# A quarter of the mask term kept directly behind the AND, ahead of the head's sums

## The chip, the core and the metric

One core of one Trainium2 chip runs the whole program. Its engines are TensorE (PE, with its weight loads as PEld), VectorE (DVE), ScalarE (ACT), GpSimd (POOL) and SyncE (SP), each with an instruction stream of its own that runs in the order written; semaphores tie them together. The metric is the device time of one execution in microseconds (us), lower is better.

## The reference

Eight graphs of 1024 nodes with 128 features go through a layer norm, a ReLU, a graph attention layer with 8 heads of 16 features, a second layer norm, an ELU, and a residual. Cut to what matters:

```python
h = maximum(layernorm(x), 0)
Wh = (h @ W).reshape(B, N, H, HEAD_DIM)
s1, s2 = einsum('bnhd,d->bnh', Wh, a1), einsum('bnhd,d->bnh', Wh, a2)
e = s1[:, :, None, :] + s2[:, None, :, :] + edge_emb[adj]
e = where(e > 0, e, 0.2 * e)
e = where((adj == 0)[..., None], -1e9, e)
alpha = softmax(e, axis=2)
out = einsum('bijh,bjhd->bihd', alpha, Wh)
x = x + elu(layernorm(out) * gamma + beta)
```

adj holds 0 and 1 and always has its diagonal.

## The kernel before

The exponential of a leaky ReLU of a sum is split by the sign of that sum. For each head a 0/1 matrix g says where s1 + s2 > 0; the adjacency is a 0/1 matrix mask. The numerator and the denominator of the softmax are then a product with g AND mask (the head's sums, 34 columns) and a product with mask alone for all heads together (the mask term, 136 columns), combined afterwards.

A graph is called a batch here, 0 to 7. Batches 1 to 4 run in a loop whose body holds two; the others are written out. Within a batch every engine walks over 8 slots, one for each head h. What each does in slot h:

- **ACT and POOL** (`gen`, L603 and L376) write g of head h + 2 in tiles of 128x1024; in batches 0 and 7 DVE writes some tiles too (L687). Four buffers of g are in use, so a head's g waits until the head four before it is done on PE.
- **DVE** first ANDs g of head h + 1 with the mask (`mask_g`, L699), then adds up the three parts of head h - 1's product (`sum_parts`, L703), then does the slot's other work: the previous batch's output in pieces (`combine`, `normalise`, `out_stats`, `out_norm`, `out_beta`, `elu_upper`, `elu_lower`) and the next batch's scores, exponents and values (`keep_scores`, `ln_in`, `row_max`, `max_diagonal`, `keep_max`, `shift_scores`, `exponents`, `values`, `split`). Among it, in four slots of the batch, it keeps a quarter q of the mask term: `find_lone` (L709) and `keep_mterm` (two instructions, L718), which read PSUM `mps` and write `summ`.
- **PE** runs head h (`head`, 64 matmuls, L505), which waits for its AND and for the sums of head h - 2; then small products for the next batch; then, behind the heads that `mterm_heads` names, a quarter of the mask term (`mterm`, 48 matmuls, L523).

`mterm_heads` is [2, 3, 5, 6] in batches 1 to 6 and [1, 2, 3, 4] in batches 0 and 7; DVE keeps each quarter in the slot after. `mps` holds one quarter only, so quarter q on PE waits until DVE has kept quarter q - 1:

```python
if q:
    pe.wait_ge(summ_done, b * T + 2 * q)
```

On PE, three steps behind heads 2, 3 and 4 belong to the next batch: `maxima_by_row` (L482), `largest` (L487) and `node_values` (L492). `largest` stands behind quarter 1 in PE's order, and behind `max_diagonal` of DVE; DVE's `keep_max` (L765) in slot 4 waits for it. The exponents that follow it release ACT's `exps` (L628). `mask_out` (L623) of ACT writes the next batch's mask, without which `mask_g` of that batch's head 0 can't run.

SP's loads of `s1bc` and `x_ln` and stores of the output, and POOL's loads of the adjacency, are issued by the same slots' progress; the change issues none of them.

Of the kernel before, what the change touches and what calls it, by code (L numbers as in the profile page):

```python
# [15 lines left out]
def gat_block(nc, x, adj, W, a1, a2, edge_emb, gamma, beta, out):  # L16
# [50 lines left out]
    def at_end(b):  # L67
        return isinstance(b, int) and b in (0, Bn - 1)
# [4 lines left out]
    def mterm_heads(b):  # L73
        return [1, 2, 3, 4] if at_end(b) else [2, 3, 5, 6]
# [7 lines left out]
    def count(tiles, b, h):  # L82

        if isinstance(b, int) and b == 0:
            return sum(tiles(0)[:h + 1])
        return sum(tiles(0)) + (b - 1) * sum(tiles(1)) + sum(tiles(b)[:h + 1])
# [4 lines left out]
    with ctx:  # L91
# [171 lines left out]
        def is_zero(n):  # L263
            return isinstance(n, int) and n == 0
# [409 lines left out]
        def _(dve):  # L674
            v = nc.vector

            def gen(b, p, h):
                n = b * H + h
                first = isinstance(b, int) and b == 0
                if not dve_tiles(b)[h]:  # L680
                    return
                dve.wait_ge(s1bc_ld[h // 2], (b + 1) * 16)
                if not (first and h < NG):
                    dve.wait_ge(acc_done, n - NG + 1)
                settle(dve)
                for j in range(dve_tiles(b)[h]):
                    v.tensor_scalar(g8[:, h % NG, j, :], s1bc[:, h, :], thr[p][:, j, h:h + 1], None,  # L687
                                    ALU.is_gt, saturate=False).then_inc(gen_dve, 1)

            def mask_g(b, p, h):  # L690

                dve.wait_ge(gen_act, count(act_tiles, b, h))
                if not is_zero(count(dve_tiles, b, h)):
                    dve.wait_ge(gen_dve, count(dve_tiles, b, h))
                if not is_zero(count(pool_tiles, b, h)):
                    dve.wait_ge(gen_pool, count(pool_tiles, b, h))
                if h == 0:
                    dve.wait_ge(mask_done, (b + 1) * K)
                v.tensor_tensor(g[:, h % NG, :, :], g[:, h % NG, :, :], mask[p][:, :, :], ALU.bitwise_and).then_inc(g_done, 1)  # L699

            def sum_parts(b, p, h):
                dve.wait_ge(acc_done, b * H + h + 1)
                v.tensor_reduce(sumg[p][:, :, h, :], acc[h % 2][:, :, 0:CP].rearrange("p t (a c) -> p t c a", a=PARTS),  # L703
                                axis=AX.X, op=ALU.add).then_inc(sumg_done, 1)

            def find_lone(b, q):

                dve.wait_ge(mterm_ps, b * (T // 2) + q + 1)
                v.tensor_scalar(lone[:, 2 * q:2 * q + 2], mps[:, :, DH], 0.0, None, ALU.is_equal).then_inc(lone_done, 1)  # L709

            def keep_mterm(b, p, q):

                dve.wait_ge(lone_done, b * (T // 2) + q + 1)
                if q == 0:
                    dve.wait_ge(wsum_done, b + 1)
                for c in range(2):
                    t = 2 * q + c
                    v.scalar_tensor_tensor(summ[p][:, t, :], wsum[p][:, :, :].rearrange("p h c -> p (h c)"), lone[:, t:t + 1],  # L718
                                           mps[:, c, 0:H * V], ALU.mult, ALU.add).then_inc(summ_done, 1)
# [90 lines left out]
            def combine(n, p, h0=0, h1=H):  # L810

                done = pieces_done(n, h0, SUM_CUTS)
                dve.wait_ge(sumg_done, n * H + h1)
                dve.wait_ge(summ_done, (n + 1) * T)
                sg = sumg[p][:, :, h0:h1, :]
                sm = summ[p][:, :, :].rearrange("p t (h c) -> p t h c", c=V)[:, :, h0:h1, :]
                nm = num[:, :, :].rearrange("p (t h) c -> p t h c", t=T)[:, :, h0:h1, :]
                r = rho[p][:, :, h0:h1].rearrange("p t (h a) -> p t h a", a=1).broadcast_to([P, T, h1 - h0, V])
                v.tensor_tensor(nm, sg[:, :, :, 0:V], r, ALU.mult).then_inc(p_rho, 1)  # L819
                v.tensor_tensor(sm, sm, sg[:, :, :, V:C], ALU.subtract).then_inc(p_sub, 1)  # L820

            def add_up(n, p, h0=0, h1=H):
                done = pieces_done(n, h0, SUM_CUTS)
                nm = num[:, :, :].rearrange("p (t h) c -> p t h c", t=T)[:, :, h0:h1, :]
                sm = summ[p][:, :, :].rearrange("p t (h c) -> p t h c", c=V)[:, :, h0:h1, :]
                dve.wait_ge(p_rho, done)
                dve.wait_ge(p_sub, done)
                v.tensor_tensor(nm, nm, sm, ALU.add).then_inc(p_add, 1)

            def normalise(n, h0=0, h1=H):  # L830
                done = pieces_done(n, h0, MEAN_CUTS)
                dve.wait_ge(p_add, n + 1 if h1 - h0 == H else n + len([c for c in SUM_CUTS if c < h1]))
                nm = num[:, :, :].rearrange("p (t h) c -> p t h c", t=T)[:, :, h0:h1, :]
                rd = rden[:, :].rearrange("p (t h) -> p t h", t=T)[:, :, h0:h1]
                v.reciprocal(rd, nm[:, :, :, DH]).then_inc(p_rden, 1)
                dve.wait_ge(p_rden, done)
                v.tensor_tensor(agg[:, :, h0 * DH:h1 * DH].rearrange("p t (h c) -> p t h c", c=DH), nm[:, :, :, 0:DH],  # L837
                                rd.rearrange("p t (h a) -> p t h a", a=1).broadcast_to([P, T, h1 - h0, DH]),
                                ALU.mult).then_inc(p_agg, 1)
# [14 lines left out]
            def out_norm(n):  # L854

                for t in range(T):
                    v.scalar_tensor_tensor(agg[:, t, :], agg[:, t, :], mv2[:, t, 0:1], gam[:, :], ALU.subtract,  # L857
                                           ALU.mult).then_inc(p_gam, 1)
# [67 lines left out]
            def batch(b, p, front, post, ahead):  # L926
                for h in range(H):
                    if h < H - 2:
                        gen(b, p, h + 2)
                    if h < H - 1:  # L930
                        mask_g(b, p, h + 1)
                    elif front:
                        mask_g(b + 1, 1 - p, 0)
                    if h:
                        sum_parts(b, p, h - 1)
                    elif post:
                        sum_parts(b - 1, 1 - p, H - 1)
                    q = mterm_heads(b).index(h - 1) if h - 1 in mterm_heads(b) else None
                    if h == 0 and post:
                        combine(b - 1, 1 - p)  # L940
                        add_up(b - 1, 1 - p)
                    if h == 1 and post:
                        normalise(b - 1)
                        out_stats(b - 1)
                    if h == 2:
                        if front:
                            keep_scores(b + 1, 1 - p)
                        if post:
                            out_norm(b - 1)
                    if h == 3 and ahead:  # L950
                        ln_in(b + 2)
                    if h == 4 and front:
                        keep_max(b + 1)
                        shift_scores(b + 1)
                        exponents(b + 1)
                    if h == 6 and front:
                        split(b + 1, 1 - p, 0)
                    if h == 7 and front:
                        split(b + 1, 1 - p, 1)
                    if q is not None:  # L960
                        find_lone(b, q)
                    if h == 3 and front:
                        row_max(b + 1)
                    if q is not None:
                        keep_mterm(b, p, q)
                    if h == 3 and front:
                        max_diagonal(b + 1)
                    if h == 4 and post:
                        out_beta(b - 1)
                    if h == 5:  # L970
                        if post:
                            elu_upper(b - 1)
                        if front:
                            values(b + 1, 1 - p)
                    if h == 6 and post:
                        elu_lower(b - 1)
                    if not front:
                        pieces(h)

            each_batch(dve, batch)  # L980
            sum_parts(Bn - 1, 1, H - 1)
            pieces(H)
# [23 lines left out]
```

## Time and profile before

| what | value |
|---|---|
| median of 3 runs | 566.3 us (562.35 to 567.02) |
| the profiled execution | 564.48 us |
| its span | 562.5 us |
| mean granted TensorE clock | 0.878 |
| DVE, PE, ACT, POOL busy | 497.5, 414.6, 404.3, 400.4 us |
| batches 0 to 7 (from one first AND to the next) | 60.7, 65.6, 67.7, 65.7, 65.1, 64.8, 59.2 and 72.6 us |

About 41 us of set-up stand ahead of batch 0. The batches' borders in the last line are 41.05, 101.76, 167.32, 235.06, 300.74, 365.86, 430.70 and 489.87 us of the span. A line of a timeline gives start, duration, engine, line of the kernel, operation, tiles and count; in brackets stands how long the engine sat idle before it, and who ended that.

### The profile page before, as it was taken

Reading aid. Unit: us, or ns where it says so; the run is one execution under the profiler, and the core shown is the slowest. Engines: PE = TensorE matmul, PEld = TensorE weight load, DVE = VectorE, ACT = ScalarE, POOL = GpSimd, SP = SyncE. Lnnn points to the kernel's source line nnn. Section 1 sums busy time; section 2 is a strip of 40 time slices with the busy share of each in tenths; the row PEclk is TensorE's granted clock in tenths of the full one; section 3 lists DMA queues with packets and bytes.
Section 4 is the critical chain, followed back from the end, with each engine's and each line's share of the span. In section 5 each row is a group of like instructions: output and inputs, shape, how many; then the busy total and the mean of one; then the engine's idle time right before and its main releaser. Section 6 shows DMA issues by size and latency. Waiting matters only on the chain.

```text
span 562.5 us, 15658 instructions
## 1 busy us (share of the span) xinstructions
PE 414.6 (74%) x6544; PEld 391.4 (70%) x6544; DVE 497.5 (88%) x858; ACT 404.3 (72%) x419; POOL 400.4 (71%) x268
## 2 busy tenths in 40 slices
PE   0758997795969585895959959597768969772960
PEld 0436996695968585885958949586768869762960
DVE  2378976997999989899799989999899999999797
ACT  1396959893879939788397957989397978992300
POOL 5249888785779887665886878788776896996101
PEclk9977999696979879799878979799797989996995
DMA  6767508493132903239032760419222421200012
GB/s 87 191 230 74 208 20 184 45 207 96 66 125 104 164 38 114 79 106 195 7 113 76 186 119 12 151 60 198 77 77 76 153 76 65 90 1 0 2 40 75
DMA packets 14393, 56.05 MB, mean 100 GB/s; under 512 B 1584, under 2 KB 1968, under 8 KB 10224
## 3 DMA queue, kind: packets, MB, share of 16 engines
q1 hardware_dynamic: 12144, 46.62, 22.8%
q0 software_dynamic: 2176, 8.39, 14.8%
q8 instruction: 54, 0.88, 0.6%
q14 instruction: 19, 0.16, 0.1%
HBM read 75.71 MB, written 4.46 MB: 143 GB/s over the span
## 4 chain that ended last, share of the span: by engine, by line
DVE 53%; PE 21%; issue 15%; ACT 6%; DMA 2%; POOL 1%; DVEq 1%; ACTq 0%; POOLq 0%
PE mps L523 10%; DVE g L699 10%; DVE sumg L703 7%; PE acc L505 7%; DVE agg L857 6%; ACT g L603 6%; DVE agg L865 4%; DVE xp L800 3%; DVE xp L803 3%; DMA x_ln<-in_x_dram 2%; DVE xp L791 2%; DVE stats L731 2%; DVE stats L844 2%; DVE agg L837 2%; DVE num L819 1%
## 5 line engine op out<-in xcount | busy, mean ns | idle before, releaser
L376 POOL TENSOR_SCALAR g<-s1bc,bigs 128x1024 uint8<-128x1024 f32 x157 | 319.2, 2033 | 74.6 <-PE acc L505 62.2
L603 ACT ACTIVATE g<-s1bc,bigs 128x1024 fp8e4<-128x1024 f32 x332 | 348.9, 1134 | 15.9 <-issue 15.9
L505 PE MATMUL acc<-xp,g 128*128 128x102 bf16 x4096 | 207.8, 211 | 20.2 <-DVE xp L803 7.8
L505 PEld LDWEIGHTS acc<-xp,g 128*128 128x128 fp8e4 x4096 | 201.8, 98 | 22.9 <-issue 22.5
L523 PE MATMUL mps<-xp,mask 128*128 128x136 bf16 x1536 | 137.8, 260 | 88.3 <-DVE summ L718 84.3
L523 PEld LDWEIGHTS mps<-xp,mask 128*128 128x128 fp8e4 x1536 | 131.9, 112 | 90.4 <-issue 90.4
L699 DVE TENSOR_TENSOR g<-g,mask 128x2048 uint32<-128x2048 uint32 x64 | 148.2, 2316 | 11.8 <-ACT mask L623 4.6
L364 POOL TENSOR_TENSOR rs<-var,minus_half 128x8 f32<-128x8 f32 x16 | 35.5, 2216 | 65.7 <-DVE var L852 32.4
L703 DVE TENSOR_REDUCE sumg<-acc 128x272 f32<-128x816 f32 x64 | 63.7, 996 | 0.0
L628 ACT ACTIVATE bd<-expo 128x128 f32<-128x128 f32 x8 | 2.5, 310 | 58.1 <-DVE expo L781 58.1
L857 DVE SCALAR_TENSOR_TENSOR agg<-agg,mv,gam 128x128 f32<-128x128 f32 x64 | 37.3, 650 | 0.0
L865 DVE SCALAR_TENSOR_TENSOR agg<-agg,rs,bet 128x128 f32<-128x128 f32 x64 | 30.2, 540 | 0.1
L731 DVE BATCH_NORM_STATS2 stats<-x_ln 128x6 f32<-128x128 f32 x64 | 13.1, 273 | 18.2 <-DMA x_ln<-in_x_dram 18.2
L390 POOL TENSOR_SCALAR xn<-x_ln,neg_mean,rs 128x128 f32<-128x128 f32 x64 | 27.9, 449 | 1.4 <-issue 1.2
L608 ACT ACTIVATE hT<-fps 128x1024 f32<-128x1024 f32 x8 | 8.2, 1023 | 25.6 <-PE fps L448 25.6
L439 PEld LDWEIGHTS mps<-pack,adj 128*128 128x128 fp8e4 x512 | 14.2, 97 | 12.6 <-issue 12.1
L791 DVE TENSOR_TENSOR xp<-fps,bd 128x1024 f32<-128x1024 f32 x16 | 19.4, 1214 | 2.7 <-PE fps L492 2.7
L718 DVE SCALAR_TENSOR_TENSOR summ<-wsum,lone,mps 128x136 f32<-128x136 f32 x64 | 19.8, 350 | 0.9
L439 PE MATMUL mps<-pack,adj 128*128 128x32 bf16 x512 | 15.4, 177 | 6.3 <-DVE mask L725 6.3
L448 PE MATMUL fps<-ident,xn 128*128 128x128 f32 x64 | 10.2, 312 | 13.3 <-POOL xn L390 13.3
L800 DVE TENSOR_TENSOR xp<-xp 128x2176 f32<-128x2176 f32 x8 | 19.3, 2418 | 0.0
L803 DVE TENSOR_TENSOR xp<-xp 128x2176 f32<-128x2176 f32 x8 | 19.3, 2412 | 0.0
(75 smaller groups left out, 336.7 us busy)
## 6 DMA issues: line engine op xcount, KB each, us to landing
s1bc<-s_rows SPq DMA_DIRECT2D x32, 1024.0 KB, 5.8
adj<-in_adj_dram POOLq DMA_DIRECT2D x8, 1024.0 KB, 15.3
x_ln<-in_x_dram SPq DMA_DIRECT2D x8, 512.0 KB, 6.3
x_res<-in_x_dram SPq DMA_DIRECT2D x8, 512.0 KB, 3.8
out_dram<-x_res SPq DMA_DIRECT2D x7, 512.0 KB, 3.2
out_dram<-x_res SPq DMA_DIRECT2D x2, 256.0 KB, 2.0
s_rows<-sT SPq DMA_DIRECT2D x8, 32.0 KB
w_sb<-in_L_gnn_W_dram SPq DMA_DIRECT2D x1, 64.0 KB, 3.3
```

The costliest lines, as they stand in the source:

```text
L364: pool.tensor_tensor(rs_[:, :], var_[:, :], minus_half[:, :], ALU.pow).then_inc(done, 1)
L376: pool.tensor_scalar(gu8[:, h % NG, j, :], s1bc[:, h, :], BIG, bigs2[p][:, j, h:h + 1], ALU.mult, ALU.add).then_inc(gen_pool, 1)
L505: last = nc.tensor.matmul(acc[h % 2][:, t, 0:CP].rearrange("p (a c) -> p a c", a=PARTS), g8[:, h % NG, j, t * P:(t + 1) * P], xp16[p][:, j ...
L523: last = nc.tensor.matmul(mps[:, c, 0:H * V].rearrange("p (h c) -> p h c", h=H), mask8[p][:, j, t * P:(t + 1) * P], xp16[p][:, j, :, a, V: ...
L603: nc.scalar.activation(g8[:, h % NG, j, :], s1, ACT.Relu, bias=bigs2[p][:, j, h:h + 1], scale=BIG, saturate=False).then_inc(gen_act, 1)
L699: v.tensor_tensor(g[:, h % NG, :, :], g[:, h % NG, :, :], mask[p][:, :, :], ALU.bitwise_and).then_inc(g_done, 1)
L703: v.tensor_reduce(sumg[p][:, :, h, :], acc[h % 2][:, :, 0:CP].rearrange("p t (a c) -> p t c a", a=PARTS), axis=AX.X, op=ALU.add).then_inc( ...
L791: v.tensor_tensor(q[:, :, c * V:c * V + DH], wh, f.broadcast_to([P, T * H, DH]), ALU.mult).then_inc(values_done, 1)
L800: v.tensor_tensor(w[1], w[0], up[0], ALU.subtract).then_inc(rest1, 1)
L803: v.tensor_tensor(w[2], w[1], up[1], ALU.subtract).then_inc(xp_done, 1)
L857: v.scalar_tensor_tensor(agg[:, t, :], agg[:, t, :], mv2[:, t, 0:1], gam[:, :], ALU.subtract, ALU.mult).then_inc(p_gam, 1)
L865: v.scalar_tensor_tensor(agg[:, t, :], agg[:, t, :], rs2[:, t:t + 1], bet[:, :], ALU.mult, ALU.add).then_inc(p_z, 1)
```

## The change

DVE's keeping of a quarter (`find_lone` and `keep_mterm`) moves from the end of its slot to directly behind `mask_g`, ahead of `sum_parts` and of the slot's other work. In slot 3 of batches 1 to 6 `row_max` stood between `find_lone` and `keep_mterm`, and `max_diagonal` behind them; these two now follow each other. Nothing is added or taken away, and no other engine's code changes.

```diff
                         mask_g(b, p, h + 1)
                     elif front:
                         mask_g(b + 1, 1 - p, 0)
+                    q = mterm_heads(b).index(h - 1) if h - 1 in mterm_heads(b) else None
+                    if q is not None:
+                        find_lone(b, q)
+                        keep_mterm(b, p, q)
                     if h:
                         sum_parts(b, p, h - 1)
                     elif post:
                         sum_parts(b - 1, 1 - p, H - 1)
-                    q = mterm_heads(b).index(h - 1) if h - 1 in mterm_heads(b) else None
                     if h == 0 and post:
                         combine(b - 1, 1 - p)
                         add_up(b - 1, 1 - p)
@@
                     if h == 7 and front:
                         split(b + 1, 1 - p, 1)
-                    if q is not None:
-                        find_lone(b, q)
                     if h == 3 and front:
                         row_max(b + 1)
-                    if q is not None:
-                        keep_mterm(b, p, q)
-                    if h == 3 and front:
                         max_diagonal(b + 1)
```

## Rows read from the trace of the kernel before

**Rows 1.** The page's first part: busy time, share of the span, instructions.

```profile
PE 414.6 (74%) x6544; PEld 391.4 (70%) x6544; DVE 497.5 (88%) x858; ACT 404.3 (72%) x419; POOL 400.4 (71%) x268
```

**Rows 2.** Who waited for whom, whole span: us in total, times, longest us.

```profile
PE mps L523 <- DVE summ L718: 84.3, 13, 10.8
...
ACT bd L628 <- DVE expo L781: 58.1, 8, 10.4
...
DVE m_bc L765 <- PE fps L487: 17.2, 8, 2.9
...
PE acc L505 <- DVE sumg L703: 6.1, 3, 2.5
...
DVE lone L709 <- PE mps L523: 3.6, 2, 2.0
```

**Rows 3.** Timeline of batch 4, slots 3 and 4, DVE and PE.

```profile
328.20 0.99 DVE L703 TENSOR_REDUCE sumg<-acc 128x272 f32<-128x816 f32 x1
...
332.63 2.27 DVE L699 TENSOR_TENSOR g<-g,mask 128x2048 uint32<-128x2048 uint32 x1
332.71 5.10 PE L523 MATMUL mps<-xp,mask 128*128 128x136 bf16 x48 [6.98 <-DVE summ L718]
...
338.16 0.17 DVE L765 COPY m_bc<-fps 128x8 f32<-128x8 f32 x1 [2.34 <-PE fps L487]
...
339.93 0.15 DVE L709 TENSOR_SCALAR lone<-mps 128x2 f32<-128x2 f32 x1
...
340.65 4.87 DVE L865 SCALAR_TENSOR_TENSOR agg<-agg,rs,bet 128x128 f32<-128x128 f32 x8
```

**Rows 4.** DVE's waits of the window 0 to 101.76 (set-up, batch 0).

```profile
DVE m_bc L765 <- PE fps L487: 2.8, 2, 2.2
```

**Rows 5.** Timeline of batch 4, slots 6 and 7, DVE and PE.

```profile
354.37 0.99 DVE L703 TENSOR_REDUCE sumg<-acc 128x272 f32<-128x816 f32 x1
...
358.58 5.60 PE L523 MATMUL mps<-xp,mask 128*128 128x136 bf16 x48 [6.20 <-DVE summ L718]
...
361.89 0.99 DVE L703 TENSOR_REDUCE sumg<-acc 128x272 f32<-128x816 f32 x1
```

**Rows 6.** Timeline of batch 0, slots 2 to 7.

```profile
57.21 3.71 PE L523 MATMUL mps<-xp,mask 128*128 128x136 bf16 x48
59.21 1.00 DVE L703 TENSOR_REDUCE sumg<-acc 128x272 f32<-128x816 f32 x1
...
62.27 2.57 DVE L699 TENSOR_TENSOR g<-g,mask 128x2048 uint32<-128x2048 uint32 x1
63.84 3.71 PE L523 MATMUL mps<-xp,mask 128*128 128x136 bf16 x48
...
74.59 0.17 DVE L765 COPY m_bc<-fps 128x8 f32<-128x8 f32 x1 [2.24 <-PE fps L487]
...
76.56 0.31 ACT L628 ACTIVATE bd<-expo 128x128 f32<-128x128 f32 x1 [5.63 <-DVE expo L781]
...
95.60 2.98 DVE L699 TENSOR_TENSOR g<-g,mask 128x2048 uint32<-128x2048 uint32 x1 [4.62 <-ACT mask L623]
```

**Rows 7.** Timeline of batch 6, slots 3 and 4.

```profile
457.92 0.99 DVE L703 TENSOR_REDUCE sumg<-acc 128x272 f32<-128x816 f32 x1
...
459.85 4.81 PE L523 MATMUL mps<-xp,mask 128*128 128x136 bf16 x48 [4.25 <-DVE summ L718]
...
465.00 0.17 DVE L765 COPY m_bc<-fps 128x8 f32<-128x8 f32 x1 [1.69 <-PE fps L487]
...
466.54 2.18 DVE L865 SCALAR_TENSOR_TENSOR agg<-agg,rs,bet 128x128 f32<-128x128 f32 x8
...
468.15 37.39 POOL L376 TENSOR_SCALAR g<-s1bc,bigs 128x1024 uint8<-128x1024 f32 x13 [4.76 <-PE acc L505]
```

**Rows 8.** Timeline of batch 7, slots 3 and 4.

```profile
516.46 5.30 PE L523 MATMUL mps<-xp,mask 128*128 128x136 bf16 x48 [10.83 <-DVE summ L718]
...
528.39 0.16 DVE L709 TENSOR_SCALAR lone<-mps 128x2 f32<-128x2 f32 x1 [1.99 <-PE mps L523]
```

## What the change should do: the prediction

> **What bounds the kernel now.** I read the page's busy shares first, then the list of waits, then the timeline slot by slot in every batch. DVE is busy 88% of the span, the other engines 71 to 74% [rows 1]. In the batches that have both a batch behind and one ahead of them, DVE stands still for little else than one wait: `keep_max` (L765) waits for PE's `largest`, 17.2 us in 8 waits [rows 2]. So DVE's own instruction stream sets the time there, and only two things move it: DVE's waits, and the length of its instructions. The far larger wait, 84.3 us of PE's mask term for `summ`, which DVE writes when it keeps a quarter [rows 2], is idle time of an engine that doesn't set the end, and is worth nothing in itself. It matters because it causes the other. Batch 4 shows how [rows 3]: quarter 1 of the mask term begins on PE only at 332.71, 6.98 us after PE was free, because DVE keeps quarter 0 last in slot 3. `largest` stands behind quarter 1 in PE's order. DVE reaches `keep_max` and waits 2.34 us, until 338.16.
>
> **What moves, part by part.** A quarter costs DVE 0.72 us (from 339.93 to 340.65 [rows 3]); it costs that in the new place too, so nothing is gained or lost by its work. What changes is what is late.
>
> *Batches 1 to 5.* In slot 3 of batch 4 the AND's work is over when L703 starts, at 328.20 [rows 3]. PE had been free since 332.71 - 6.98 = 325.73, so quarter 0 is computed before that, and DVE can keep it at 328.20 with no wait. It is kept at about 329.0, and quarter 1 can start at 329.2 instead of 332.71: 3.5 us earlier. It lasts 5.10, at most the 5.60 that the slowest quarter took [rows 5], and ends by 334.3 to 334.8, and `largest` by 0.4 later (estimate). DVE's next AND starts at 332.63 as before, since slot 3 only has its order changed, and ends 2.2 us later at 334.83. Then come quarter 1 (0.72, already computed, 0 to 0.5 us ahead) and the sums (0.92, the step to the next start), and `keep_max` is reached at 336.5, over a microsecond after `largest`. The whole wait goes. Its size over batches 1 to 5: 17.2 [rows 2] less 2.8 for set-up and batch 0 [rows 4] less 1.69 for batch 6 [rows 7] = 12.7 us. Against it stands `max_diagonal`, which now follows `row_max` directly; the same kind of dependent pair elsewhere (L709 and L718) costs under 0.1 us, so 0.4 us in five batches. Net -12.3.
>
> What is late next: everything in slot 4 behind `keep_max` moves up, and with it `exps` on ACT. ACT idles 58.1 us for those exponents in 8 waits [rows 2], over 7 us each, so it has room. POOL's gen is held by PE's heads, and these come earlier too. `ln_in` starts 0.72 us later, so POOL's layer norm does too; its result is needed only at the end of the batch. No DMA is issued by the moved steps; SP's loads of the next x_ln wait for that layer norm and have more than half a batch.
>
> *Slots 6 and 7 of the same batches.* PE had been free since 358.58 - 6.20 = 352.38, and the AND ends at 354.37 [rows 5], so quarter 2 is ready. Quarter 3 then starts at about 355.3 and, even at 5.60, ends at 360.9, before the next AND ends at 361.89 [rows 5]. No new wait. PE's head 7 ends some 3 us earlier; this gives nothing on DVE. `split` and with it `xp_done` come 0.72 later in slot 7; PE's head 0, so far held behind the late head 7, has more than that to spare. Zero.
>
> *The sums*, everywhere, come 0.72 us later in their slot. Who waits for them is head h + 1 on PE: 6.1 us in three waits [rows 2], all in batch 7 and in slots without a quarter. Zero.
>
> *Batch 0* has its quarters one slot earlier, and here the new place is too early. In slot 2 the AND ends at 59.21, but quarter 0 started on PE at 57.21 and ends at 60.92 [rows 6]: DVE waits 1.7 us. `sum_parts`, `keep_scores` and the next AND (62.27 before [rows 6]) queue behind it. In slot 3 the AND ends at 62.27 + 1.7 + 2.5 = 66.5, quarter 1 at 63.84 + 3.71 = 67.55: another 1.1. In slot 4 quarter 2 now stands ahead of `keep_max`, 0.72. Against this is the 2.24 us for which `keep_max` waited anyway [rows 6]. Net 1.7 + 1.1 + 0.7 - 2.2 = +1.3, and 0.1 for quarter 2, +1.4. This is not hidden: ACT, idle 5.63 us, starts `exps` at 76.56 when DVE allows it, then runs without a gap until the mask for which DVE waits 4.62 us at 95.60 [rows 6]. So the delay reaches the next batch. Its bounds are 0 (ACT catches up) and 2.8 (no cushion).
>
> *Batch 6* has no `ln_in` in slot 3, so quarter 1 doesn't fit. Kept at 457.92 + 0.8, quarter 1 starts at 458.9 instead of 459.85 and, at 4.81, ends at 463.7 [rows 7]; the AND of slot 4 ends at 462.5; DVE waits 1.2 us for the quarter, then the quarter and the sums: `keep_max` at 465.4 against 465.00, but with 0.72 less behind it. `out_beta` starts at 466.1 instead of 466.54. That is a gain of 0.4. The eight instructions of `out_beta` took 2.18 us while POOL was idle until 468.15 [rows 7], and 4.87 in batch 4 while POOL worked [rows 3]. Head 4, which releases POOL, comes about 0.9 us earlier too, so the second half of `out_beta` falls into POOL's work, +1.2. Bounds: 0 and 2.7, the whole difference. Net +0.8.
>
> The Trainium skill (SBUF — State Buffer, section Who interferes with whom) states that a VectorE instruction with two SBUF inputs and a GpSimd instruction that reads SBUF exclude each other for a whole instruction; the two durations above agree, and by the rule the batch would lose 0.8, by the durations with an idle POOL alone it would win 0.4.
>
> *Batch 7* has two waits of `find_lone` for the mask term, 3.6 us together [rows 2], the second of 1.99 [rows 8]. Quarter 1 waited 10.83 us on PE and started at 516.46 [rows 8], because quarter 0 was kept behind `out_norm` and the sums. Now it is kept some 5.4 us earlier, quarter 1 ends by 516.4, before DVE asks for it; quarters 2 and 3 follow at the pace of PE (a quarter of 3.7 and a head of 3.2), where I leave 0.3 us of wait. -3.3. Nothing else bounds the tail, which is DVE's.
>
> **The sum.** -12.3 + 1.4 + 0.8 - 3.3 = -13.4. The profiled execution took 564.48, so 551.1; its time is 1.8 below the median of 566.3. I say 551.
>
> **Rivals.**
>
> *POOL takes it back, 557 us.* If the shift puts more of DVE's two-input instructions into POOL's work, they lengthen. `out_norm` and `out_beta` lie in POOL's work already in batches 1 to 5, which speaks against; POOL's heads come earlier, which speaks for. Price: about 1.2 us, as in batch 6, in each of five batches, 6. The skill's page above names this as an exclusive lock, and would give this result.
>
> *The quarter isn't ready, 558 us.* If quarter 1 or 3 ends after the AND in batches 1 to 5 (spare 0 to 1 us), the wait only changes its name. It decides from a quarter of over 6 us on; the longest seen was 5.60. Half of the 12.7 would stay: 557 to 558.
>
> *The wait moves to the AND, 566 us.* DVE, no longer held, could find g not written and wait at L699 for ACT or POOL. Then only the losses of batch 0 count: no change. Against it: ACT's and POOL's idle time, and that L699 hardly waits in batches 1 to 6 now.
>
> *The sums are late, 587 us.* If PE's heads waited for `sum_parts`, each of 32 quarters would put its 0.72 us into a loop of DVE and PE: +23, slower. It decides once a head starts as soon as its sums are there. The rows show such waits only three times, none behind a quarter.
>
> **Chances.** The forecast 0.70; POOL 0.12; quarter not ready 0.06; wait moves 0.08; sums late 0.04. About 1% is what a measurement of this kernel can tell from no change: the first three are faster by more (0.88), the fourth is within it (0.08), the last slower (0.04). The range: low, batch 0 free (-1.4), batch 6 without POOL's share (-1.2), and a fifth of what `out_beta` loses to POOL in five batches given back (5 x 2.7 / 5 = 2.7), 551 - 5.3 = 546; high 558, with the first two rivals.
>
> **What would show it.** L765's wait gone in batches 1 to 5 and under 0.2 in batch 6; quarter 1 starting about 1 us behind the AND; new waits of `find_lone` for PE of 1.7 and 1.1 us in batch 0 and about 1.2 in batch 6; those of batch 7 mostly gone; batches 1 to 5 shorter by 2.3 to 2.9 each; PE's wait for `summ` down by 30 to 45 us. The prediction is wrong if L699 or L709 waits in batches 1 to 5, or if DVE's busy time grows by more than 3 us.

## The result, and the profile after

The changed kernel took 549.6 us (median of 4 runs, 548.7 to 551.1), the kernel before 565.2 in the runs beside it: a ratio of 0.973, with an interval of 0.968 to 0.978. That is faster by 2.7%. The profiled execution has a span of 549.2 us against 562.5, so 13.3 less.

First the page's busy times, as in [rows 1]:

```profile
PE 418.5 (76%) x6544; PEld 394.8 (72%) x6544; DVE 500.0 (91%) x858; ACT 404.0 (74%) x419; POOL 410.2 (75%) x268
```

DVE's share rose to 91%, yet its busy time rose too, by 2.5 us. So its idle time fell by 15.8 (from 65.0 to 49.2), and 2.5 of that went to longer instructions. Who waited for whom, whole span (us in total, times, longest), against [rows 2]:

```profile
ACT bd L628 <- DVE expo L781: 57.3, 8, 9.7
...
PE mps L523 <- DVE summ L718: 47.8, 14, 5.0
...
PE acc L505 <- DVE xp L803: 35.6, 7, 7.1
...
DVE lone L709 <- PE mps L523: 4.9, 3, 1.9
...
DVE m_bc L765 <- PE fps L487: 0.7, 1, 0.7
```

`keep_max` (L765) fell from 17.2 us to the 0.7 of set-up. PE's wait for `summ` fell by 36.5, but PE now waits 35.6 us for the splits (7.8 in one wait before): most of this idle time only changed its name. Three waits of `find_lone` (L709) are new, in batches 0 and 6.

I measure a batch from DVE's AND of its head 1 to the next batch's; in the profiled executions, in us:

| | batch 0 | 1 to 5 | 6 | 7 | sum |
|---|---|---|---|---|---|
| before | 55.5 | 328.9 | 59.2 | 72.6 | 516.3 |
| after | 55.3 | 316.0 | 61.9 | 69.8 | 503.0 |
| change | -0.2 | -13.0 | +2.7 | -2.8 | -13.3 |
| forecast | +1.4 | -12.3 | +0.8 | -3.3 | -13.4 |

Batch 4, slots 3 and 4, in the timeline after (start, duration, engine, line; [rows 3]):

```profile
321.29 0.15 DVE L709 TENSOR_SCALAR lone<-mps 128x2 f32<-128x2 f32 x1
...
322.24 5.10 PE L523 MATMUL mps<-xp,mask 128*128 128x136 bf16 x48 [4.82 <-DVE summ L718]
...
327.27 0.38 PE L487 MATMUL fps<-smax_diag,ones 8*128 8x8 f32 x2
...
329.90 0.15 DVE L765 COPY m_bc<-fps 128x8 f32<-128x8 f32 x1
...
330.87 3.10 DVE L865 SCALAR_TENSOR_TENSOR agg<-agg,rs,bet 128x128 f32<-128x128 f32 x8
```

Quarter 0 is kept without a wait at 321.29. Quarter 1 starts on PE 0.95 us behind that and is over at 327.34; `largest` is over at 327.65, 2.2 us ahead of `keep_max`. This is the forecast chain. But `out_beta` (L865) took 3.10 us instead of 4.87, which I had not forecast. The groups of batches 1 to 5 show what else moved. First before, then after (busy, mean ns of one, then idle before):

```profile
L699 DVE TENSOR_TENSOR g<-g,mask 128x2048 uint32<-128x2048 uint32 x41 | 93.5, 2281 | 3.7 <-issue 3.1 <-ACT g L603 0.4
...
L865 DVE SCALAR_TENSOR_TENSOR agg<-agg,rs,bet 128x128 f32<-128x128 f32 x40 | 23.6, 657 | 0.0
...
L800 DVE TENSOR_TENSOR xp<-xp 128x2176 f32<-128x2176 f32 x5 | 12.1, 2417 | 0.0
...
L780 DVE TENSOR_SCALAR expo<-expo 128x64 f32<-128x64 f32 x5 | 5.1, 1029 | 0.2
...
L765 DVE COPY m_bc<-fps 128x8 f32<-128x8 f32 x5 | 0.8, 167 | 12.8 <-PE fps L487 12.8
```

```profile
L699 DVE TENSOR_TENSOR g<-g,mask 128x2048 uint32<-128x2048 uint32 x41 | 99.7, 2432 | 1.8 <-issue 1.4
...
L865 DVE SCALAR_TENSOR_TENSOR agg<-agg,rs,bet 128x128 f32<-128x128 f32 x40 | 15.8, 463 | 0.0
L800 DVE TENSOR_TENSOR xp<-xp 128x2176 f32<-128x2176 f32 x5 | 14.1, 2827 | 0.0
...
L780 DVE TENSOR_SCALAR expo<-expo 128x64 f32<-128x64 f32 x5 | 1.3, 254 | 0.2
...
L765 DVE COPY m_bc<-fps 128x8 f32<-128x8 f32 x5 | 0.8, 155 | 0.0
```

`keep_max` gave back its 12.8 us of waits. Beside it stand two shifts of some 14 us each that all but cancel. Shorter: `out_beta` by 7.8, the exponents (L774 and L780) by 5.3, L876 by 1.0. Longer: the ANDs by 6.2, the two splits by 4.4, the combining instructions L820 and L828 by 4.0. No instruction was added or taken away in these groups. The same instructions met other neighbours on POOL: the timelines below show it for `out_beta` and the splits, for the rest it is inferred. Which part of the change did which is the question for the runs.

### The profile page after: what moved, and what is told of

Read it like the earlier page. It is cut to its first block and busy times, and to the rows that moved or that the text cites. A ratio compares the mean times of both kernels' runs of the same rounds, so it can differ in the third digit from the quotient of the medians.

```text
span 549.2 us, 15658 instructions
## 1 busy us (share of the span) xinstructions
PE 418.5 (76%) x6544; PEld 394.8 (72%) x6544; DVE 500.0 (91%) x858; ACT 404.0 (74%) x419; POOL 410.2 (75%) x268
## 5 line engine op out<-in xcount | busy, mean ns | idle before, releaser
L376 POOL TENSOR_SCALAR g<-s1bc,bigs 128x1024 uint8<-128x1024 f32 x157 | 329.8, 2101 | 34.8 <-PE acc L505 20.7
L505 PE MATMUL acc<-xp,g 128*128 128x102 bf16 x4096 | 220.2, 217 | 43.7 <-DVE xp L803 35.6
L505 PEld LDWEIGHTS acc<-xp,g 128*128 128x128 fp8e4 x4096 | 213.7, 101 | 47.3 <-issue 46.6
L523 PE MATMUL mps<-xp,mask 128*128 128x136 bf16 x1536 | 128.9, 250 | 47.8 <-DVE summ L718 47.8
L699 DVE TENSOR_TENSOR g<-g,mask 128x2048 uint32<-128x2048 uint32 x64 | 154.3, 2412 | 10.3 <-ACT mask L623 4.4
L523 PEld LDWEIGHTS mps<-xp,mask 128*128 128x128 fp8e4 x1536 | 123.5, 106 | 49.5 <-issue 49.5
L390 POOL TENSOR_SCALAR xn<-x_ln,neg_mean,rs 128x128 f32<-128x128 f32 x64 | 29.9, 479 | 1.4 <-issue 1.2
L731 DVE BATCH_NORM_STATS2 stats<-x_ln 128x6 f32<-128x128 f32 x64 | 13.1, 278 | 18.1 <-DMA x_ln<-in_x_dram 18.1
L865 DVE SCALAR_TENSOR_TENSOR agg<-agg,rs,bet 128x128 f32<-128x128 f32 x64 | 24.0, 443 | 0.1
L618 ACT ACTIVATE sT<-fps 8x1024 f32<-8x1024 f32 x7 | 7.1, 1015 | 21.0 <-PE fps L456 21.0
L803 DVE TENSOR_TENSOR xp<-xp 128x2176 f32<-128x2176 f32 x8 | 22.3, 2785 | 0.0
L800 DVE TENSOR_TENSOR xp<-xp 128x2176 f32<-128x2176 f32 x8 | 21.9, 2736 | 0.0
L448 PE MATMUL fps<-ident,xn 128*128 128x128 f32 x64 | 10.2, 312 | 13.3 <-POOL xn L390 13.3
```

The lines of the kernel that those rows point to most:

```text
L376: pool.tensor_scalar(gu8[:, h % NG, j, :], s1bc[:, h, :], BIG, bigs2[p][:, j, h:h + 1], ALU.mult, ALU.add).then_inc(gen_pool, 1)
L390: last = pool.tensor_scalar(xn[:, t, :], x_ln[:, t, :], neg_mean[:, t:t + 1], rs[:, t:t + 1], ALU.add, ALU.mult)
L505: last = nc.tensor.matmul(acc[h % 2][:, t, 0:CP].rearrange("p (a c) -> p a c", a=PARTS), g8[:, h % NG, j, t * P:(t + 1) * P], xp16[p][:, j ...
L523: last = nc.tensor.matmul(mps[:, c, 0:H * V].rearrange("p (h c) -> p h c", h=H), mask8[p][:, j, t * P:(t + 1) * P], xp16[p][:, j, :, a, V: ...
L803: v.tensor_tensor(w[2], w[1], up[1], ALU.subtract).then_inc(xp_done, 1)
L865: v.scalar_tensor_tensor(agg[:, t, :], agg[:, t, :], rs2[:, t:t + 1], bet[:, :], ALU.mult, ALU.add).then_inc(p_z, 1)
```

## The experiments

All durations below come from profiled executions; medians and ratios stand against runs of the kernel before on the same chip. The diffs are cut, and against the changed kernel unless the text says otherwise. A kernel is called by its name in the expectations.

**Two quarters at a time** (`q01_early`, `q23_early`). Does the gain come from quarters 0 and 1 (whose place frees `keep_max`) and the loss from 2 and 3?

```diff
-                    if q is not None:
+                    early = q is not None and (q in (0, 1))
+                    if early:
                         find_lone(b, q)
                         keep_mterm(b, p, q)
...
+                    if q is not None and not early:
```

> Quarters 0 and 1 are kept behind the AND, quarters 2 and 3 at the end of their slot as before. Theory (the gain is the wait of keep_max in slot 4, which only quarters 0 and 1 touch): the wait is gone in batches 1 to 5 (12.7 us) and out_beta stays at 3.1 to 3.3 us. Second part of the theory (early quarters 2 and 3 let PE's head 7 end early, POOL then writes g while DVE splits and ANDs): with them back, the two splits return to 2.42 us and no AND takes 3.1 us, which is worth 1.5 to 3 us in each of batches 1 to 5; the loop's border, where DVE stood 2.6 us before and 0.5 us after, stands at 2.6 again. Sum: 545 to 550. Rival (what counts is that the whole mask term on PE is early): half of the gain stays, 556 to 560.

The last line stands at the old places, for the quarters that aren't early; it is the same in every kernel below that has `early`. The other kernel has `q in (2, 3)` in the first line.

> The other half: quarters 2 and 3 behind the AND, 0 and 1 as before. Theory: the wait of keep_max stays at 2.3 to 2.9 us in each of batches 1 to 5; splits of 2.8 to 2.9 us and ANDs of 3.1 us appear, about +1 to +2 us a batch; the loop's border gives back 2.1 us; batch 7 keeps its two waits of find_lone. Sum: 563 to 570. Rival (the whole mask term being early counts): half of the gain, 556 to 560.

With quarters 0 and 1 alone: 544.3 us, 0.964 (0.959 to 0.969), just under the 545 expected; batches 1 to 5 took 310.8, 5.2 less than with all four. With 2 and 3 alone: 577.5, 1.021 (1.016 to 1.027); batches 1 to 5 took 335.6, 6.7 more than before, worse than I had expected. So the change is two changes of opposite sign: -18.1 and +6.7 us in these batches, -13.0 together. The longer L820 and L828 mostly don't come from quarters 2 and 3: with quarters 0 and 1 alone they are 3.2 us longer than before, too; no run shows why. In the second kernel's batch 4 the wait is still there, `out_beta` is long, and the split and slot 7's AND are long as well:

```profile
342.44 0.17 DVE L765 COPY m_bc<-fps 128x8 f32<-128x8 f32 x1 [2.96 <-PE fps L487]
...
345.50 4.55 DVE L865 SCALAR_TENSOR_TENSOR agg<-agg,rs,bet 128x128 f32<-128x128 f32 x8
...
360.54 2.91 DVE L800 TENSOR_TENSOR xp<-xp 128x2176 f32<-128x2176 f32 x1
...
364.51 3.12 DVE L699 TENSOR_TENSOR g<-g,mask 128x2048 uint32<-128x2048 uint32 x1
```

**Is it the wait, or the late quarter behind it?** This kernel (`largest_first`) keeps the quarters in their old places and has PE run `largest` ahead of quarter 1 in slot 3. Its diff is against the kernel before.

```diff
+                    if h == 3 and front:
+                        largest(b + 1, fps)
                     if h in mterm_heads(b):
...
-                        elif h == 3:
-                            largest(b + 1, fps)
```

> DVE's order as in the kernel before; PE runs largest ahead of the mask term's quarter of slot 3 instead of behind it. Theory (keep_max waits only because largest stands behind the late quarter 1): the wait of L765 is gone in batches 0 to 6 (16.7 us at most), although PE's wait for summ stays near 84 us; batch 7 keeps its 3.6 us. Time 549 to 555. Rival (earlier quarters are needed, as they bring PE, ACT and POOL forward): no change, 562 to 566.

558.1 us, 0.987 (0.982 to 0.993): between the two expectations. The timeline of its batch 4 and its list of waits tell why:

```profile
324.88 0.59 PE L487 MATMUL fps<-smax_diag,ones 8*128 8x8 f32 x2 [7.58 <-DVE smax_diag L761]
325.40 5.58 PE L523 MATMUL mps<-xp,mask 128*128 128x136 bf16 x48
...
327.87 0.14 DVE L765 COPY m_bc<-fps 128x8 f32<-128x8 f32 x1
...
331.02 0.16 DVE L709 TENSOR_SCALAR lone<-mps 128x2 f32<-128x2 f32 x1 [2.23 <-PE mps L523]
```

```profile
DVE lone L709 <- PE mps L523: 18.6, 10, 2.5
```

`keep_max` no longer waits, but `find_lone` does, 3.2 us further on, for the quarter that still starts at 325.40. The first wait hid a second one. Quarter 0 kept earlier is what lets both start earlier; the next run has that alone.

**Quarter 0 alone** (`q0_only`), in batches 1 to 5, all other quarters in the old places:

```diff
-                    if q is not None:
+                    early = q is not None and (q == 0 and not (isinstance(b, int) and b in (0, Bn - 2, Bn - 1)))
+                    if early:
```

> Only quarter 0 is kept behind the AND, and only in batches 1 to 5; everything else in the old order. Theory (the wait of keep_max comes from quarter 1 starting late, and quarter 1 starts late because quarter 0 is kept late): the wait is gone in batches 1 to 5, which take as long as in q01_early (310.8 us together); batches 0, 6 and 7 as before (55.5, 59.2, 72.6): 544 to 548. Rival (quarter 1 must be kept early as well): keep_max or find_lone waits 1 us or more in slot 4, 550 to 556.

548.3 us, 0.971 (0.964 to 0.977), just over the 544 to 548 expected, with the old order in batches 0, 6 and 7; batches 1 to 5 took 310.1, as much as with quarters 0 and 1 (310.8). The place of this one quarter, five times in the run, is the whole gain of these batches. Of the 18.9 us that they gain against before, the waits of `keep_max` are 12.8; `out_beta` gives 10.4 and the exponents 5.2; longer ANDs (2.8) and more idle time ahead of them (2.0), above all, take the rest back. Batch 4 shows what `out_beta` now stands beside:

```profile
325.41 4.29 POOL L390 TENSOR_SCALAR xn<-x_ln,neg_mean,rs 128x128 f32<-128x128 f32 x8 [0.17 <-issue]
```

```profile
327.55 2.29 DVE L865 SCALAR_TENSOR_TENSOR agg<-agg,rs,bet 128x128 f32<-128x128 f32 x8
```

POOL's layer norm is eight instructions of 0.54 us, its g tiles take 1.1 us or more each. Beside the first, `out_beta` takes 2.29 us (2.18 with POOL idle for most of it [rows 7], and as much in batch 7 after, where POOL ran nothing); beside the second, 4.87 [rows 3].

**Why do quarters 2 and 3 cost?** In batch 4 the split of slot 6 began 0.84 us behind the AND's end before (the AND is one of 2.28 us from 352.17, the split one of 2.42 from 355.29), and 1.56 us behind it after. First POOL's tiles before, one by one, in batch 4, slots 6 and 7, then after, then DVE after:

```profile
352.58 2.86 POOL L376 TENSOR_SCALAR g<-s1bc,bigs 128x1024 uint8<-128x1024 f32 x1 [1.81 <-PE acc L505]
...
355.53 3.17 POOL L376 TENSOR_SCALAR g<-s1bc,bigs 128x1024 uint8<-128x1024 f32 x1
```

```profile
340.54 3.26 POOL L376 TENSOR_SCALAR g<-s1bc,bigs 128x1024 uint8<-128x1024 f32 x1
...
343.89 1.12 POOL L376 TENSOR_SCALAR g<-s1bc,bigs 128x1024 uint8<-128x1024 f32 x1
...
345.10 4.21 POOL L376 TENSOR_SCALAR g<-s1bc,bigs 128x1024 uint8<-128x1024 f32 x1
```

```profile
340.61 2.28 DVE L699 TENSOR_TENSOR g<-g,mask 128x2048 uint32<-128x2048 uint32 x1
342.81 0.15 DVE L709 TENSOR_SCALAR lone<-mps 128x2 f32<-128x2 f32 x1
...
344.45 2.82 DVE L800 TENSOR_TENSOR xp<-xp 128x2176 f32<-128x2176 f32 x1
347.20 1.21 DVE L876 SCALAR_TENSOR_TENSOR x_res<-e_out,x_res 128x1024 f32<-128x1024 f32 x1
348.34 3.12 DVE L699 TENSOR_TENSOR g<-g,mask 128x2048 uint32<-128x2048 uint32 x1
```

Before, a tile (352.58) waits out the AND and ends at 355.44, just as the split starts at 355.29; the next tile waits until the split is done. After, the first tile ends at 343.80, and in the longer gap a second one starts at 343.89. The split, begun at 344.45, overlaps it by 0.56 us and takes 2.82 instead of 2.42; before, an overlap of 0.15 had cost nothing. The next tile slips in ahead of slot 7's AND, which takes 3.12 instead of 2.28. The Trainium skill (SBUF — State Buffer, section Who interferes with whom) states that of VectorE and GpSimd the one that issues first gets the pair of ports that they share for the whole instruction, and the other is blocked; the tile that ends at 345.01 and the 0.40 us on the split agree. But there was a rival: quarter 3 computed earlier makes PE's head 7 earlier, which hands POOL its buffer earlier. The next kernel (`q01_pad`) leaves PE late (quarters 2 and 3 in the old places) and widens only the gap, with an instruction of 0.79 us that reads PSUM and whose output is unused:

```diff
+        pad = sb("pad", [P, 6], F32)
...
+                    if h in (6, 7) and not at_end(b):
+                        dve.wait_ge(acc_done, b * H + h)
+                        v.reduce_max(pad[:, :], acc[(h - 1) % 2][:, 0:6, 0:CP], axis=AX.X)
```

> As q01_early (544.3 us), with one idle extra instruction of DVE of about 0.7 us, which reads only PSUM and writes 6 numbers nobody uses, between the AND and the sums of slots 6 and 7 in batches 1 to 6. PE's order and the places of all quarters are as in q01_early, so PE's head 7 stays late. Theory (what costs is the gap on DVE between the AND and the split: in 1.6 us instead of 0.9 POOL ends one tile and begins a second, on which the split, and later the AND, wait): splits of 2.8 to 2.9 us instead of 2.41 and ANDs of 3.1 in slot 7; 1.4 us of the instructions themselves plus 1 to 2 of lengthening in each of 6 batches: 558 to 565. Rival (the lengthening comes from PE's and POOL's earlier heads): splits stay at 2.41, 6 x 1.4 = 8.4 us: 552 to 554.

(A line has a number higher by one here: L700, the AND, is L699 elsewhere.) 555.3 us, 0.986 (0.980 to 0.992). The time is nearer to the rival's figure, and yet the durations decide against it:

```profile
342.20 2.28 DVE L700 TENSOR_TENSOR g<-g,mask 128x2048 uint32<-128x2048 uint32 x1
344.40 0.79 DVE L942 TENSOR_REDUCE pad<-acc 128x6 f32<-128x612 f32 x1
...
346.02 2.85 DVE L801 TENSOR_TENSOR xp<-xp 128x2176 f32<-128x2176 f32 x1
...
354.67 2.85 DVE L804 TENSOR_TENSOR xp<-xp 128x2176 f32<-128x2176 f32 x1
```

The gap is 1.54 us here, and both splits take 2.85 us, though the quarters behind them are as late as before; the rival asked for 2.41. Slot 7's AND stayed at 2.28 here, so this part of the cost needs the place of quarter 2 as well. In the changed kernel this quarter no longer stands between slot 6's split and L876, so L876 follows the split at once and POOL's tile comes only after both, ahead of the AND; this is read from the timelines, and no run isolates it. I had put the longer AND (0.84 us in each of six batches) into the expectation, which is in part why the time came out lower.

The opposite test (`q23_front`) keeps PE early and closes the gap: quarters 2 and 3 directly in front of the AND.

```diff
+                    if q in (2, 3) and not at_end(b):
+                        find_lone(b, q)
+                        keep_mterm(b, p, q)
...
-                    if q is not None:
+                    if q in (0, 1) or (q is not None and at_end(b)):
```

> The changed kernel, but in batches 1 to 6 quarters 2 and 3 are kept in front of the AND instead of behind it: PE's mask term and head 7 are early as in the changed kernel, while between the AND and the split there are only the sums, as before. Theory of the gap: the splits are back at 2.41 us; the AND of slot 7, which now has the quarter's 0.72 us in front of it, may still wait for a POOL tile. Time 544 to 547. Rival (head 7 early is what lengthens the splits): splits stay at 2.8 to 2.9, 549 to 550.

543.9 us, 0.964 (0.958 to 0.969), as expected of the gap. In batch 4:

```profile
337.15 2.41 DVE L699 TENSOR_TENSOR g<-g,mask 128x2048 uint32<-128x2048 uint32 x1
339.49 1.00 DVE L703 TENSOR_REDUCE sumg<-acc 128x272 f32<-128x816 f32 x1
340.41 2.42 DVE L800 TENSOR_TENSOR xp<-xp 128x2176 f32<-128x2176 f32 x1
```

The split is back at 2.42 in a gap of 0.85 us. Both tests agree: what lengthens the splits is the gap between two instructions of DVE that exclude POOL, not PE's pace. Slot 7's AND took 2.40 here, though L876 follows the split at once here too: quarter 3 stands between L876 and the AND.

**Batches 0 and 6 in the old order** (`b06_old`), where the forecast had the quarters come too early:

```diff
+                    early = q is not None and (not (isinstance(b, int) and b in (0, Bn - 2)))
```

> The changed order in batches 1 to 5 and 7, the old order in batches 0 and 6. Theory (batch 6 lost 2.7 us by its own early quarters: find_lone waits 1.4 us and out_beta, an AND and the splits fall into POOL's work; batch 0 is even): batch 6 returns from 61.9 to about 59.2 us, time 546 to 548. Rival (batch 6 is long because POOL enters it in another state after batch 5): 549 to 550.5.

548.3 us, 0.970 (0.964 to 0.975), between the two expectations; the interval overlaps that of the changed kernel. Batch 6 took 59.5 us instead of 61.9 (before the change 59.2); batch 0, at 54.9, is about even. The old order isn't always worth 2.4 us in batch 6: in the kernel with quarter 0 alone it took 61.5, with a wait of 1.12 us at an AND for POOL's g tiles, 0.75 more on L852 and 0.39 more at `keep_max`. Whether this goes by how batch 5 leaves POOL, no run isolates.

**Towards the best of both.** Quarters 0 and 1 behind the AND in batches 1 to 5 and 7, all else old (`q01_mid`); and a second one (`front_mid`) that also has 2 and 3 in front of the AND in batches 1 to 5, run beside the changed kernel once more (`changed_again`).

```diff
+                    early = q is not None and (q in (0, 1) and not (isinstance(b, int) and b in (0, Bn - 2)))
```

> Quarters 0 and 1 behind the AND in batches 1 to 5 and 7, everything else in the old order. It puts together what the runs so far found: batches 1 to 5 and 7 as in q01_early, batch 6 at 59.2 to 59.5 us instead of 61.9. Theory: 541 to 543. Rival (the parts don't add up, as POOL's state passes from batch to batch): 544 to 546.

```diff
+                    late = isinstance(b, int) and b in (0, Bn - 2)
+                    if q in (2, 3) and not late and not at_end(b):
...
+                    if q in (0, 1) and not late:
...
+                    if q is not None and (late or (at_end(b) and q in (2, 3))):
```

> In batches 1 to 5 quarters 0 and 1 directly behind the AND and quarters 2 and 3 directly in front of it; batches 0 and 6 in the old order; batch 7 with quarters 0 and 1 behind the AND. It joins the places that did best in each batch: batches 1 to 5 as in q23_front (309.6 us together, with no wait at the loop's border), batch 6 as in the kernel before or b06_old (59.2 to 59.5), batch 7 as in q01_early (69.2). Theory: 539 to 542. Rival (POOL's state at the entry of batch 6 decides its length, as q01_mid's 60.7 hints): 541.5 to 544, no better than q01_mid.

> The changed kernel once more, unaltered, on the chip and beside the runs of the kernel before that front_mid is compared with. Expected 548 to 552, so that front_mid stands 7 to 11 us below it.

541.8 us, 0.959 (0.953 to 0.965), the second 543.7, 0.961 (0.957 to 0.965), and the changed kernel again 552.6, 0.977 (0.973 to 0.981). The second beats the change by 8.9 us beside it; the first didn't run beside it, but its ratio is as low. The second missed its 539 to 542 and lies in its rival's range, though batches 1 to 5 took 308.1 us and batch 6 59.8. Which of the two is better isn't settled: from the first AND of head 1 on, the second took 493.0 us and the first 495.8, but its set-up was 3.0 us longer in that execution.

## Why the prediction was right, and where it was wrong

The time came out at 549.6 for 551, and the span's change at -13.3 for -13.4. That closeness is owed in part to two steps that failed in opposite directions. It is also closer than the runs can tell: -13.3 compares two single executions, while the medians fell by 15.7 (565.2 to 549.6), and by 12.5 when the changed kernel ran again (565.0 to 552.6).

- *Batches 1 to 5, the chain.* As forecast: the wait is gone, quarter 1 starts 0.95 us behind `find_lone`, `largest` is early, no wait of `find_lone` came in. That the late keeping of quarter 0 is the cause is shown: its place alone brings all of it, and moving `largest` alone only moves the wait. Batch by batch the gains were 1.3, 4.2, 2.1, 2.2 and 3.2 us, none of them within the 2.3 to 2.9 that I had given as a sign.
- *Slots 6 and 7, "Zero", failed.* I asked only whether the quarter was ready and who waits for the sums, not what the 0.72 us between the AND and the split lets POOL start. It costs 5.2 us net over the five batches (316.0 against 310.8): the splits are 4.4 longer and the ANDs 3.9, against 2.3 less at the border of the loop's body and 1.1 less on L876, above all. The rival "POOL takes it back" named this price within a microsecond (6) but another road to it: I put it to PE's earlier heads, and the runs show the gap for the splits; the ANDs' share also needs quarter 2 out of its old place, as read above.
- *"Everything in slot 4 behind `keep_max` moves up" was mis-sized.* I counted only the wait. `out_beta` and the exponents also got away from POOL's g tiles and onto its short instructions, 7.8 + 5.3 us. I had a fifth of `out_beta`'s loss (2.7) in the low end of the range, and nothing for the exponents.
- *The wait moves to the AND; the sums are late.* Neither came: in batches 1 to 5 the AND's idle time fell from 3.7 to 1.8 us, and over the whole span PE waits 4.6 us for the sums, against 6.1 [rows 2].
- *The end of the loop body* was not in the sum and gave 2.1 us (below). It is part of the net price of slots 6 and 7.
- *Batch 0: +1.4 forecast, -0.2 measured.* Both waits came, 1.59 us (1.7 forecast) and 1.87 (1.1 forecast), and `keep_max` came 1.34 later [rows 6]. The step that failed is that this delay passes on whole. L781, the last of the exponents, took 1.03 us before, beside POOL's g tiles, which had begun at 75.34; after, POOL was still at its layer norm, the tiles began at 78.26, and L781 took 0.18. So ACT's `exps` started only 0.46 later, and the mask's AND as much; that AND then took 2.29 instead of 2.98. L781 before, then batch 0 after:

```profile
75.49 1.03 DVE L781 TENSOR_SCALAR expo<-expo 128x64 f32<-128x64 f32 x1
```

```profile
60.82 0.16 DVE L709 TENSOR_SCALAR lone<-mps 128x2 f32<-128x2 f32 x1 [1.59 <-PE mps L523]
...
67.45 0.16 DVE L709 TENSOR_SCALAR lone<-mps 128x2 f32<-128x2 f32 x1 [1.87 <-PE mps L523]
...
75.93 0.16 DVE L765 COPY m_bc<-fps 128x8 f32<-128x8 f32 x1
...
76.80 0.18 DVE L781 TENSOR_SCALAR expo<-expo 128x64 f32<-128x64 f32 x1
77.02 0.31 ACT L628 ACTIVATE bd<-expo 128x128 f32<-128x128 f32 x1 [6.22 <-DVE expo L781]
...
96.06 2.29 DVE L699 TENSOR_TENSOR g<-g,mask 128x2048 uint32<-128x2048 uint32 x1 [4.40 <-ACT mask L623]
```

- *Batch 6: +0.8 forecast, +2.7 measured.* `find_lone` waited 1.40 us (forecast 1.2) and `out_beta` took 3.75, 1.57 more than before (forecast 1.2). What was missed is again slots 6 and 7: slot 7's AND 3.12, both splits 2.91, together 1.8 more. But their places alone don't decide the batch: with quarters 2 and 3 in the old places (`q01_early`) it took 61.9 as well, with splits of 2.42 and a wait of `find_lone` of 2.04.
- *Batch 7: -3.3 forecast, -2.8 measured.* Both waits are gone, the 0.3 that I had left for them too, but `out_norm` took 0.43 longer beside POOL. "Nothing else bounds the tail" failed by 0.65 us: PE's last head, after 3.18 us of waiting for the sums (2.04 before), took 5.60 us at a granted clock of 0.50, the level of 1.2 GHz, instead of 3.20 at 1.00, and DVE's last sums of a head waited for it.
- *DVE's busy time* grew by 2.5 us, under the 3 at which I had called the prediction wrong. As a sign that POOL takes nothing back this sum was blind: in batches 1 to 5 some 14 us went each way.

## What to carry to other kernels

When a group of steps is moved, price each member by itself: here one quarter of four brought the gain of the inner batches, and two cost 5 us of it. For each place ask three things: is its input there, what does it release, and how wide does it make the gap between two instructions that keep another engine out of memory; here a gap that let one more instruction of that engine begin was paid for by the next one. Before removing a wait by moving what is waited for, look at what the late cause reaches next, or the wait only changes its name.

## What the runs showed of the hardware that I had not expected

The longer POOL's single instructions were beside `out_beta`, the more its eight instructions lost. They took 2.18 us with POOL idle, 2.29 beside instructions of 0.54 us, 3.10 in batch 4 after, where g tiles followed the short instructions at 332.60, and 4.87 before beside tiles of 1.1 us. The two kinds of POOL instruction differ in more than length, so that length alone decides is not shown.

The border of the loop's body cost DVE 2.6 us before and 0.5 after. Its first AND there, before, after, and in the kernel with the added instruction:

```profile
235.06 2.29 DVE L699 TENSOR_TENSOR g<-g,mask 128x2048 uint32<-128x2048 uint32 x1 [2.62 <-issue]
```

```profile
229.30 2.58 DVE L699 TENSOR_TENSOR g<-g,mask 128x2048 uint32<-128x2048 uint32 x1 [0.54 <-issue]
```

```profile
231.27 2.29 DVE L700 TENSOR_TENSOR g<-g,mask 128x2048 uint32<-128x2048 uint32 x1 [2.60 <-issue]
```

Where the quarter (a wait and short instructions) ends the body, the gap is 2.6 to 3.6 us over the kernels here; where the split of 2.4 to 2.9 us ends it, 0 to 0.7. In three of the former (2.8 to 3.6) a tile of POOL is named as what ended it, so not all of it is the border. That the long instruction covers the branch is inferred: no run edited the branch itself.

The set-up's length varies between executions of one kernel: DVE's first AND of head 1 came at 46.2 us in one profile of the changed kernel and at 48.9 in the other. A difference of under 3 us between two profiled spans therefore proves nothing until the batches are compared one by one.
